# A gather pass with one register load a step and eight record buffers, and a scatter pass whose VectorE builds the one-hot first and reads its ramp and dots from PSUM

## The chip, the cores and the metric

The kernel runs on one core of a Trainium2 chip. The metric is the device time of one execution in microseconds (us). A core has five engines: TensorE (PE in the profile), VectorE (DVE), ScalarE (ACT), GpSimd (POOL) and SyncE (SP); a "q" behind a name is the engine's sequencer, which issues DMAs.

## The reference

Two message-passing layers run over one graph of 12,500 nodes (160 features each: 64 scalars and 32 vectors of 3) and 200,000 edges (`src`, `dst`), each behind a layer norm and a ReLU, each added to its input. Cut to the core:

```python
# layer 0 (h = relu(layernorm(x))): gather at src, sum at dst
weight = silu(edge_attr_10 @ W_fc1) @ W_fc2              # 192 per edge: w0, w1, w2, w3
gs, gv = x1s[src], x1v[src]                              # x1 = a linear map of h
mid = concat(w0*gs*e_s, w3*dot(gv, e_v)/sqrt(3), w1*gs*e_v, w2*gv*e_s)   # 384 per edge
agg = segment_sum(mid, dst)
# layer 1: gather at dst, sum at src
w0, w1, w2, w3, w4 = split(relu(edge_attr_64 @ W_fc1) @ W_fc2)           # 224 per edge
xs, xv = s[dst], v[dst]
tp = concat(w0*xs, w3*dot(xv, sh1), w1*xs*sh1, w2*xv, w4*cross(xv, sh1))
agg = segment_sum(tp, src)
```

The edges come sorted by `dst`.

## The kernel before

The work goes through stages with a barrier between them. First it counts and ranks the edges and writes an edge record of 12 words (destination, place in source order, source, directions). `group_table` then makes groups of edges: 880 of 256 edges by destination (`ng`) and 488 of 512 by source (`ng1`), each within one block of 128 nodes. It leaves a table of four integers for each group in SBUF, `ints`: first edge, first node, the block to store to when the group is a block's last one (0: nothing is stored), and a fourth that was zero.

**Gather pass** (`edges_gnn0`, 440 steps of two groups, 512 edges in 4 tiles of 128). In a step, SyncE loads the records (`ids`, L1423) and the transposed attributes (`eT`, L1424) of both groups; ScalarE casts the source indices (L1453); GpSimd issues four indirect DMAs that gather 128 rows of x1 each into `gath` (L1441); TensorE makes the edge weights (L1587 into `h`, L1593 into `w`); VectorE builds the one-hot of the destination (L1532, against a ramp 0..127 that lies in PSUM), the dots (L1543) and the message (L1549 to L1560); ScalarE scales the gathered rows (L1461) and spreads parts of the message (L1472); TensorE sums the message by the one-hot (L1577), two steps later; VectorE adds each group's sum to a running accumulator (L1514); SyncE stores it (L1408), conditionally. All of these buffers were four deep, and the loop was unrolled four times. The message of a step frees its buffers.

**Scatter pass** (`to_source_order`, 440 steps). SyncE loads records, edge features and the 128 node rows of the block. VectorE makes places and the one-hot (`make_places`: `local` L1676, `hot` L1683, `past` L1688, `at` L1694); TensorE transposes the one-hot (L1826) and the features (L1835), and picks the node rows by it into PSUM `nps` (L1859); ScalarE copies them to `near` (L1761); VectorE takes dots from them (`inner`, L1705 and L1711); TensorE's second layer leaves the weights in `wps` (L1882), and VectorE multiplies (`products`, L1725 to L1734). One product, `w1x`, is transposed (L1871 into `xps`), mixed by TensorE (L1894 into `yps`) and copied out by ScalarE (`take_mixed`, L1796). GpSimd scatters the finished rows of 1,300 bytes to their places in source order with four indirect DMAs a step (L1931). `row`, `ids` and the loads are eight deep: SyncE loads step i when the rows of step i-8 are out.

**Second edge pass** (`edges_gnn1`, 488 steps of one group). SyncE loads 650 KB of rows (L1986) and stores accumulators (L1975); ScalarE (L1999) and VectorE (L2026 to L2040) finish the message; TensorE sums (L2058); VectorE accumulates (L2016).

Every engine runs its own program in the order in which it is written, and waits on semaphores (`wait_ge`). `load_ints` makes SyncE read table entries from SBUF into registers (L57). `shifted(i, u, k, by)` gives another step's index and buffer. `settle` is a semaphore bump behind a wait.

Of the kernel before, what the change touches and what calls it, by code (L numbers as in the profile page):

```python
# [7 lines left out]
ALU = mybir.AluOpType  # L8
# [12 lines left out]
LN_EPS = 1e-5  # L21
OUT_OF_BOUNDS = 1 << 20
# [454 lines left out]
def group_table(nc, C, stage, count, nb, n_edges, size, ng, meta_dram, table, ints):  # L477
# [5 lines left out]
    with ctx:  # L483
# [27 lines left out]
        def _(dve):  # L511
# [34 lines left out]
            nc.vector.memset(ints[:, :, 3], 0).then_inc(ints_ready, 1)  # L546
            dve.wait_ge(ints_ready, 5)
# [817 lines left out]
def edges_gnn0(nc, C, unsorted, turned, turned_a, rec, rec_a, x1, table, ints, Wn, ng, agg):  # L1365
# [4 lines left out]
    U = UNROLL  # L1370
    n = ng // 2
    ctx = ExitStack()
    with ctx:
# [4 lines left out]
        gath = [a.sb(f"gath{i}", [P, TILES, D]) for i in range(U)]  # L1378
# [8 lines left out]
        acc = [a.sb(f"acc{i}", [P, 2, AGG0]) for i in range(U)]  # L1387
# [4 lines left out]
        gath_in = [a.sem(f"gath_in{i}") for i in range(U)]  # L1392
        acc_out = [a.sem(f"acc_out{i}") for i in range(U)]
# [5 lines left out]

        @block.sync  # L1400
        def _(sp):
            def store(i, u):

                sp.wait_ge(acc_ready, i * 2 + 2)
                settle(sp, C)
                found = load_ints(nc, mybir.EngineType.SP, ints[0:1, bass.ds(i * 2, 2), 2], [agg.shape[0] - 1] * 2)
                for h in range(2):
                    sp.dma_start(agg[bass.ds(found[h], 1), :, :].rearrange("g p f -> p (g f)"), acc[u][:, h, :],  # L1408
                                 cond=found[h] != 0).then_inc(acc_out[u], 16)

            def run(attributes, records):
                def step(i, u, k):
                    if not before(i, 5):
                        store(i - 5, (u - 5) % U)

# [9 lines left out]
                loop_pairs(sp, n, step, peel=2, step=U)  # L1425
            either(sp, unsorted, lambda: run(turned_a, rec_a), lambda: run(turned, rec))
            for i in range(n - 5, n):
                store(i, i % U)
            for u in range(U):
                sp.wait_ge(acc_out[u], 32 * (n // U))  # L1430

        @block.gpsimd
        def _(pool):
            def step(i, u, k):

                if not before(i, U):
                    pool.wait_ge(msg_ready, i - (U - 1))
                pool.wait_ge(src_ready, i + 1)
                settle(pool, C)
                for j in range(TILES):  # L1440
                    pool.indirect_dma_start(  # L1441
                        out=gath[u][:, j, :], out_offset=None, in_=x1,
                        in_offset=bass.IndirectOffsetOnAxis(ap=src[u][:, j:j + 1], axis=0)).then_inc(gath_in[u], 16)
# [3 lines left out]
        def _(act):  # L1447
            def take_sources(i, u, k):

                act.wait_ge(in_[u], k * 64 + 64)  # L1450
                if not before(i, U):
                    act.wait_ge(gath_in[u], k * (16 * TILES))
                nc.scalar.copy(src[u][:, :], ids[u][:, :, R_SRC]).then_inc(src_ready, 1)  # L1453

            def scale(i, u, k):

                act.wait_ge(gath_in[u], (k + 1) * (16 * TILES))
                if not before(i, 2):
                    act.wait_ge(msg_ready, i - 1)
                for j in range(TILES):  # L1460
                    last_ = nc.scalar.activation(gsc[u % 2][:, j, :], gath[u][:, j, :], ACT.Copy, scale=ids[u][:, j, R_EA:R_EA + 1])  # L1461
# [21 lines left out]
            def step(i, u, k):  # L1483
                if not is_last(i, n):
                    take_sources(*shifted(i, u, k, 1))
                if not before(i, 1):
                    scale(*shifted(i, u, k, -1))
                hidden(i, u, k)
                if not before(i, 1):
                    spread(*shifted(i, u, k, -1))  # L1490
            take_sources(0, 0, 0)
            loop_pairs(act, n - U, step, peel=1, step=U)
# [6 lines left out]
        def _(dve):  # L1499
            nc.vector.memset(acc[U - 1][:, :, :], 0.0).then_inc(zeroed, 1)  # L1500
# [4 lines left out]
            def add_group(i, u, k, h):  # L1505


                if h == 0 and not before(i, U):
                    dve.wait_ge(acc_out[u], k * 32)
# [3 lines left out]
                prev = acc[u][:, 0, :] if h else acc[(u - 1) % U][:, 1, :]  # L1513
                nc.vector.scalar_tensor_tensor(acc[u][:, h, :], prev, table[:, 2, bass.ds(i * 2 + h, 1)],  # L1514
                                               aps[h][:, 0:AGG0], ALU.mult, ALU.add).then_inc(acc_ready, 1)

            def step(i, u, k):
# [8 lines left out]
                if not before(i, 2):  # L1526
                    add_group(*shifted(i, u, k, -2), 0)
# [6 lines left out]
                if not before(i, 2):  # L1534
                    add_group(*shifted(i, u, k, -2), 1)
                dve.wait_ge(gath_in[u], (k + 1) * (16 * TILES))
                gs = gath[u][:, :, 0:MS]
                gv = gath[u][:, :, MS:D].rearrange("p j (c f) -> p j c f", c=3)
# [63 lines left out]
def to_source_order(nc, C, unsorted, feat, feat_a, rec, rec_a, mixed, table, ints, Wn, ng, n_edges, rows_b):  # L1602
# [6 lines left out]
    with ctx:  # L1609
# [19 lines left out]
        xps, yps = a.ps("x"), a.ps("y")  # L1629
# [6 lines left out]
        dots_ready, dot_ready, row_ready, padded, pad_out = (  # L1636
            a.sem(s) for s in ("dots_ready", "dot_ready", "row_ready", "padded", "pad_out"))
# [3 lines left out]
        def _(sp):  # L1641
# [4 lines left out]
            def run(features, records):  # L1646
                def step(i, u, k):
# [3 lines left out]
                    limits = [rec.shape[0] - G, mixed.shape[0] - P, mixed.shape[0], 0]  # L1651
# [12 lines left out]
        def _(dve):  # L1664
# [3 lines left out]
                .then_inc(padded, 1)  # L1668

            def make_places(i, u, k):  # L1670
# [12 lines left out]
                nc.vector.tensor_tensor(hot[v][:, :, :], bcast(C["node_ramp"][:, :], 1, TILES), bcast(local[v][:, :], 2, P),  # L1683
# [15 lines left out]
            def inner(i, u, k):  # L1699
# [5 lines left out]
                nc.vector.tensor_tensor(dots[:, :, :, :], vectors(v), bcast(ids[u][:, :, R_SH:R_SH + 3], 3, MV), ALU.mult)\  # L1705
# [450 lines left out]
```

## Time and profile before

| | |
|---|---|
| median of 3 runs | 8175.86 us (8175.76 to 8176.56) |
| profiled execution, own time | 8154.78 us |
| its span (first to last instruction) | 8152.8 us |
| busy share of the span | PE 88%, DVE 77%, ACT 59%, POOL 48% |
| GpSimd's first to last indirect DMA, gather pass | 1230.2 to 3631.9 us |
| the same, scatter pass | 4156.2 to 6554.2 us |

The rest of the span is the sorting ahead of the gather pass, the node stages between the passes and after the last one. Busy shares leave out waits and the issuing of DMAs. Durations come from the one profiled execution, which took 21 us less than the median.

### The profile page before, as it was taken

The page shows a single profiled execution, that of the slowest core. Times are in us where ns is not written, and L with a number is a line of the kernel's source. Part 1 is how long each engine was busy: PE and PEld are TensorE (multiplying, and loading weights), DVE is VectorE, ACT ScalarE, POOL GpSimd, SP SyncE. Part 2 cuts the span into 40 slices and gives each one's busy share as a digit, 9 for nine tenths or more (in the row PEclk, how much of TensorE's full clock was granted, in tenths as well). Part 3 has the DMA queues.
Part 4 walks back from the last instruction along what each step waited for, and adds up shares of the span by engine and source line. Part 5 has one row for each costly group of instructions (what it writes and reads, how often), then busy time and mean ns, then how long its engine had stood idle before and what let it go on. Part 6 is the DMA issues. An engine that isn't in the chain of part 4 may idle for free. (4 is left out here: it accounts for less than half of the span.)

```text
span 8152.8 us, 178404 instructions
## 1 busy us (share of the span) xinstructions
PE 7161.1 (88%) x30300; PEld 4669.9 (57%) x30300; DVE 6311.8 (77%) x17113; ACT 4798.1 (59%) x19030; POOL 3880.2 (48%) x4034
## 2 busy tenths in 40 slices
PE   5884699999999999989978888888888889999997
PEld 1110235555555555548867777777777744555556
DVE  6997677888888888854457777777777789999995
ACT  0595116777777777753334444444444479999993
POOL 0000237777777777742257777777777710000002
PEclk9999999999999999985589999999999999999999
DMA  0002222233333333363345555555555467777778
GB/s 15 4 0 91 65 69 68 74 74 76 77 78 78 80 83 83 84 62 117 116 135 178 178 176 176 174 171 175 168 171 165 116 193 248 250 251 250 248 245 264
DMA packets 1133110, 1085.51 MB, mean 133 GB/s; under 512 B 419394, under 2 KB 1040742, under 8 KB 1132350
## 3 DMA queue, kind: packets, MB, share of 16 engines
q1 hardware_dynamic: 938958, 630.55, 27.7%
q0 software_dynamic: 194096, 454.39, 18.3%
q14 instruction: 43, 0.35, 0.0%
q8 instruction: 13, 0.21, 0.0%
HBM read 724.70 MB, written 622.82 MB: 165 GB/s over the span
## 5 line engine op out<-in xcount | busy, mean ns | idle before, releaser
L1931 POOL DMA_INDIRECT rows_by_source<-route_row,route_at x1760 | 1857.1, 1055 | 586.4 <-issue 541.6
L1441 POOL DMA_INDIRECT edge_gath<-x,edge_src x1760 | 1753.8, 996 | 667.8 <-issue 548.6
L2058 PE MATMUL edge_a<-edge_row,edge_hot 128*128 128x384 f32 x3904 | 1332.2, 494 | 84.3 <-ACT edge_row L1999 76.0
L1999 ACT ACTIVATE edge_row<-edge_row 128x32 f32<-128x32 f32 x5856 | 1272.4, 308 | 140.6 <-DMA edge_row<-rows_by_source 135.9
L1577 PE MATMUL edge_a<-edge_msg,edge_hot 128*128 128x384 f32 x3520 | 1279.1, 507 | 0.7 <-DVE edge_acc L1514 0.7
L2058 PEld LDWEIGHTS edge_a<-edge_row,edge_hot 128*128 128x128 f32 x3904 | 702.7, 189 | 713.3 <-issue 272.9
L1577 PEld LDWEIGHTS edge_a<-edge_msg,edge_hot 128*128 128x128 f32 x3520 | 644.9, 193 | 711.8 <-issue 317.9
L1472 ACT ACTIVATE edge_msg<-edge_ws,edge_ids 128x64 f32<-128x64 f32 x3520 | 882.4, 335 | 2.2 <-DVE edge_ws L1549 2.2
L1349 POOL DMA_DIRECT2D out<-node_out x98 | 53.0, 540 | 1533.9 <-DVE node_out L1287 1531.9
L1882 PE MATMUL route_w<-all_fc,route_hid 128*128 128x224 f32 x3520 | 739.5, 353 | 0.0
L1593 PE MATMUL edge_w<-all_fc,edge_hid 100*128 100x192 f32 x3520 | 682.1, 337 | 64.3 <-ACT edge_hid L1480 59.1
L1593 PEld LDWEIGHTS edge_w<-all_fc,edge_hid 100*128 100x128 f32 x3520 | 576.0, 191 | 273.6 <-ACT edge_hid L1480 250.1
L1725 DVE TENSOR_TENSOR route_w1x<-route_w,route_near 128x256 f32<-128x256 f32 x440 | 186.9, 425 | 600.5 <-PE route_w L1882 600.4
L1826 PE MATMUL route_t<-all_ident,route_hot 128*128 128x128 f32 x1760 | 277.3, 280 | 419.9 <-DVE route_hot L1683 419.9
L1882 PEld LDWEIGHTS route_w<-all_fc,route_hid 128*128 128x128 f32 x3520 | 632.8, 190 | 0.2
L1461 ACT ACTIVATE edge_scaled<-edge_gath,edge_ids 128x160 f32<-128x160 f32 x1760 | 607.6, 416 | 1.9 <-DMA edge_gath<-x,edge_src 1.9
L1754 ACT ACTIVATE route_hid<-route_f 128x256 f32<-128x256 f32 x440 | 168.7, 383 | 705.4 <-PE route_f L1847 705.4
L1859 PE MATMUL route_n<-route_node,route_hotT 128*128 128x160 f32 x3520 | 552.1, 300 | 0.0
L1514 DVE SCALAR_TENSOR_TENSOR edge_acc<-edge_acc,all_table,edge_a 128x384 f32<-128x384 f32 x880 | 533.4, 606 | 18.0 <-PE edge_a L1577 17.7
L1587 PE MATMUL edge_h<-edge_eT,all_fc 10*100 10x512 f32 x880 | 491.3, 638 | 21.2 <-DMA edge_eT<-in_ea10T 21.2
L1553 DVE TENSOR_TENSOR edge_msg<-edge_w,edge_scaled 128x256 f32<-128x256 f32 x440 | 186.8, 424 | 412.4 <-ACT edge_scaled L1461 411.6
L1453 ACT CAST edge_src<-edge_ids 128x4 int32<-128x4 f32 x440 | 86.5, 196 | 711.8 <-DMA edge_eT<-in_ea10T 711.7
(280 smaller groups left out, 13963.2 us busy)
## 6 DMA issues: line engine op xcount, KB each, us to landing
edge_row<-rows_by_source SPq DMA_DIRECT2D x488, 650.0 KB
agg<-edge_acc SPq DMA_DIRECT2D x1368, 192.0 KB
route_node<-mixed SPq DMA_DIRECT2D x880, 80.0 KB
route_feat<-in_feat SPq DMA_DIRECT2D x880, 64.0 KB
node_agg<-agg SPq DMA_DIRECT2D x196, 192.0 KB
edge_gath<-x,edge_src POOLq DMA_INDIRECT x1760
rows_by_source<-route_row,route_at POOLq DMA_INDIRECT x1760
mixed<-node_mixed POOLq DMA_DIRECT2D x98, 176.0 KB
```

The lines of the kernel that those rows point to most:

```text
L1441: pool.indirect_dma_start(out=gath[u][:, j, :], out_offset=None, in_=x1, in_offset=bass.IndirectOffsetOnAxis(ap=src[u][:, j:j + 1], axis=0 ...
L1461: last_ = nc.scalar.activation(gsc[u % 2][:, j, :], gath[u][:, j, :], ACT.Copy, scale=ids[u][:, j, R_EA:R_EA + 1])
L1472: last_ = nc.scalar.activation(msg[u % 2][:, j, 96 * (c + 1):96 * (c + 1) + MS], ws[u % 2][:, j, :], ACT.Copy, scale=ids[u][:, j, R_EA + 1 ...
L1514: nc.vector.scalar_tensor_tensor(acc[u][:, h, :], prev, table[:, 2, bass.ds(i * 2 + h, 1)], aps[h][:, 0:AGG0], ALU.mult, ALU.add).then_inc ...
L1577: last_ = nc.tensor.matmul(aps[h][:, 0:AGG0], hot[v][:, 2 * h + j, :], msg[v][:, 2 * h + j, :], start=j == 0, stop=j == 1)
L1587: nc.tensor.matmul(hps[0:H0, :], Wn["fc1_0"][0:ATTR0, :], eT[u][:, :], start=True, stop=True).then_inc(fc1, 1)
L1593: last_ = nc.tensor.matmul(wps[v][:, j * W_STRIDE:j * W_STRIDE + WN0], hid[0:H0, j * P:(j + 1) * P], Wn["fc2_0"][0:H0, :], start=True, sto ...
L1859: last_ = nc.tensor.matmul(nps[:, j * W_STRIDE:j * W_STRIDE + D], hotT[v][:, j * P:(j + 1) * P], node[u][:, j // 2, :], start=True, stop=True)
L1882: last_ = nc.tensor.matmul(wps[:, j * W_STRIDE:j * W_STRIDE + WN1], hid[v][:, (j // 2) * P:(j // 2 + 1) * P], Wn["fc2_1"][:, (j % 2) * WN1 ...
L1931: pool.indirect_dma_start(out=rows_b, out_offset=bass.IndirectOffsetOnAxis(ap=at[u][:, j:j + 1], axis=0), in_=row[u][:, j, :], in_offset=N ...
L1999: last_ = nc.scalar.activation(triple(u, YSH)[:, j, c, :], row[u][:, j, B_Y:B_Y + MV], ACT.Copy, scale=direction(u, c, c + 1)[:, j, :])
L2058: last_ = nc.tensor.matmul(aps[u][:, 0:AGG1], hot[v][:, j, :], row[u][:, j, B_W2V:WIDE], start=j == 0, stop=j == TILES - 1)
```

## The change

`group_table` fills the fourth integer with the store target of an earlier group: 12 groups earlier in the gather pass, 6 in the second edge pass (`LATE0`, `LATE1` steps of 6). So one register load a step gives SyncE all that it needs.

In the gather pass SyncE now loads the records of a step first and then stores the accumulators of six steps before (five before the change). `ids`, `eT` and `src` get eight buffers, gathered rows and accumulators stay at four (`SLOTS`); the loop is unrolled eight times; ScalarE casts the sources two steps ahead, not one. In the second edge pass SyncE also loads first and stores afterwards.

In the scatter pass VectorE copies the ramp to PSUM once; the one-hot reads it there. `inner` reads the picked rows from `nps` instead of `near`, so the next pick also waits for `dots_ready`. A step begins with `make_places` and goes on with `products`. `yps` moves into the PSUM tile of `xps`; so `turn_products` waits for `y_out` of the step before, and `mix_products` no longer does.

```diff
+LATE0, LATE1 = 6, 6
@@ group_table
-            nc.vector.memset(ints[:, :, 3], 0).then_inc(ints_ready, 1)
+            nc.vector.memset(ints[:, 0:behind, 3], 0).then_inc(ints_ready, 1)
+            nc.vector.tensor_copy(ints[:, behind:ng, 3], wide[0:1, 3, 0:ng - behind]).then_inc(ints_ready, 1)
@@ edges_gnn0
-    U = UNROLL
+    U, SLOTS = LONG_UNROLL, 4
-        gath = [a.sb(f"gath{i}", [P, TILES, D]) for i in range(U)]
+        gath = [a.sb(f"gath{i}", [P, TILES, D]) for i in range(SLOTS)]
-        acc = [a.sb(f"acc{i}", [P, 2, AGG0]) for i in range(U)]
+        acc = [a.sb(f"acc{i}", [P, 2, AGG0]) for i in range(SLOTS)]
                 def step(i, u, k):
-                    if not before(i, 5):
-                        store(i - 5, (u - 5) % U)
-
+                    limits = [rec.shape[0] - G, C["blocks"] * P, agg.shape[0] - 1, agg.shape[0] - 1]
                     if not before(i, U):
                         sp.wait_ge(msg_ready, i - (U - 1))
                         sp.wait_ge(spread_ready, i - (U - 1))
                         settle(sp, C)
-                    found = load_ints(nc, mybir.EngineType.SP, ints[0:1, bass.ds(i * 2, 2), 0], [rec.shape[0] - G] * 2)
+                    found = load_ints(nc, mybir.EngineType.SP, ints[0:1, bass.ds(i * 2, 2), :].rearrange("o g w -> o (g w)"),
+                                      limits * 2)
                     for h in range(2):
-                        at = found[h]
+                        at = found[4 * h]
                         sp.dma_start(ids[u][:, 2 * h:2 * h + 2, :], group_rows(records, at)).then_inc(in_[u], 16)
                         sp.dma_start(eT[u][:, h * G:(h + 1) * G], attributes[:, bass.ds(at, G)]).then_inc(in_[u], 16)
+                    if not before(i, LATE0):
+
+                        sp.wait_ge(acc_ready, (i - LATE0) * 2 + 2)
+                        settle(sp, C)
+                        for h in range(2):
+                            store((u - LATE0) % SLOTS, h, found[4 * h + 3])
...
-                if not is_last(i, n):
-                    take_sources(*shifted(i, u, k, 1))
+                if not (isinstance(i, int) and i >= n - 2):
+                    take_sources(*shifted(i, u, k, 2, U))
@@ to_source_order
-        xps, yps = a.ps("x"), a.ps("y")
+        xps, ramp_ps = a.ps("x"), a.ps("ramp")
+        yps = xps[:, 2 * P:2 * P + TILES * MV]
+            nc.vector.tensor_copy(ramp_ps[:, 0:P], C["node_ramp"][:, :]).then_inc(ramp_ready, 1)
-                nc.vector.tensor_tensor(hot[v][:, :, :], bcast(C["node_ramp"][:, :], 1, TILES), bcast(local[v][:, :], 2, P),
+                nc.vector.tensor_tensor(hot[v][:, :, :], bcast(ramp_ps[:, 0:P], 1, TILES), bcast(local[v][:, :], 2, P),
                                         ALU.is_equal).then_inc(hot_ready, 1)
-                nc.vector.tensor_tensor(dots[:, :, :, :], vectors(v), bcast(ids[u][:, :, R_SH:R_SH + 3], 3, MV), ALU.mult)\
+                gathered = nps[:, :].rearrange("p (j f) -> p j f", j=TILES)[:, :, MS:D].rearrange("p j (c f) -> p j c f", c=3)
+                nc.vector.tensor_tensor(dots[:, :, :, :], gathered, bcast(ids[u][:, :, R_SH:R_SH + 3], 3, MV), ALU.mult)\
             def step(i, u, k):
+                make_places(i, u, k)
                 if not before(i, 2):
                     products(*shifted(i, u, k, -2, U))
-                make_places(i, u, k)
@@ to_source_order, TensorE: pick
                     pe.wait_ge(near_ready, i)
+                    pe.wait_ge(dots_ready, i)
@@ turn_products
-                    pe.wait_ge(xev, i)
+                    pe.wait_ge(y_out, i)
@@ mix_products
-
-                if not before(i, 1):
-                    pe.wait_ge(y_out, i)
@@ edges_gnn1, SyncE
-                first = load_ints(nc, mybir.EngineType.SP, ints[0:1, bass.ds(i, 1), 0], limits[0:1])[0]
-                sp.dma_start(row[u][:, :, 0:ROW_B], group_rows(rows_b, first, G1)).then_inc(in_[u], 16)
+                found = load_ints(nc, mybir.EngineType.SP, ints[0:1, bass.ds(i, 1), :].rearrange("o g w -> o (g w)"), limits)
+                sp.dma_start(row[u][:, :, 0:ROW_B], group_rows(rows_b, found[0], G1)).then_inc(in_[u], 16)
+                if not before(i, LATE1):
+
+                    sp.wait_ge(acc_ready, i - LATE1 + 1)
+                    settle(sp, C)
+                    store((u - LATE1) % U, found[3])
```

How the instructions stand on SyncE in the loop of the gather pass, one step from the kernel before (TENSOR_LOAD is the register load, `agg<-edge_acc` a store):

```order
L57 TENSOR_LOAD all_ints
L1408 REGISTER_ALU x2
L1408 ISA
L1408 DMA agg<-edge_acc 128x384
L1417 REGISTER_ALU
L57 ISA
L57 TENSOR_LOAD all_ints
L1423 ISA
L1423 DMA edge_ids<-records 128x24
L1424 REGISTER_ALU
L1424 DMA edge_eT<-in_ea10T 10x256
```

And in the changed kernel, the same stretch of the same loop (lines are those of the changed file):

```order
L58 TENSOR_LOAD all_ints
L1424 ISA
L1424 DMA edge_ids<-records 128x24
L1425 REGISTER_ALU
L1425 DMA edge_eT<-in_ea10T 10x256
L1428 ISA
L1410 REGISTER_ALU x2
L1410 ISA
L1410 DMA agg<-edge_acc 128x384
```

The stores have moved from ahead of the loads to behind them, and the second register load is gone. (Loads and stores come twice in a step, once for each group.)

VectorE in the scatter pass, one step of the kernel before (products of step i-2, places and one-hot of step i, dots of step i-1):

```order
L1725 TENSOR_TENSOR route_w1x<-route_w,route_near 128x256
L1729 TENSOR_TENSOR route_row<-route_w,route_near 128x4x64
L1730 TENSOR_TENSOR route_row<-route_w,route_near 128x4x96
L1732 TENSOR_TENSOR route_row<-route_w,route_near 128x4x96
L1734 TENSOR_TENSOR route_row<-route_w,route_dot 128x4x32
L1676 TENSOR_TENSOR route_local<-route_ids,all_table 128x4
L1683 TENSOR_TENSOR route_hot<-all_node_ramp,route_local 128x512
L1688 TENSOR_SCALAR route_past<-route_local 128x4
L1694 TENSOR_TENSOR route_at<-route_past,route_ids 128x4
L1705 TENSOR_TENSOR route_dots<-route_near,route_ids 128x384
L1711 TENSOR_REDUCE route_dot<-route_dots 128x128
```

And of the changed kernel:

```order
L1692 TENSOR_TENSOR route_local<-route_ids,all_table 128x4
L1699 TENSOR_TENSOR route_hot<-route_ramp,route_local 128x512
L1704 TENSOR_SCALAR route_past<-route_local 128x4
L1710 TENSOR_TENSOR route_at<-route_past,route_ids 128x4
L1742 TENSOR_TENSOR route_w1x<-route_w,route_near 128x256
L1746 TENSOR_TENSOR route_row<-route_w,route_near 128x4x64
L1747 TENSOR_TENSOR route_row<-route_w,route_near 128x4x96
L1749 TENSOR_TENSOR route_row<-route_w,route_near 128x4x96
L1751 TENSOR_TENSOR route_row<-route_w,route_dot 128x4x32
L1722 TENSOR_TENSOR route_dots<-route_n,route_ids 128x384
L1728 TENSOR_REDUCE route_dot<-route_dots 128x128
```

The four instructions of the places stand ahead of the five products now, and the one-hot and the dots read `route_ramp` and `route_n`, which are PSUM tiles.

## Rows read from the trace of the kernel before

**Rows 1.** Busy time by window; columns in the first line, us, x instructions.

```profile
core 0: us, PE busy (x) PEld busy (x) DVE busy (x) ACT busy (x) POOL busy (x), PEclk, DMA share, GB/s
1300.00:3300.00 2000.00, 1968.81 (x6719) 1114.15 (x6718) 1659.86 (x4107) 1449.68 (x5227) 1487.53 (x1494) 0.99 0.31 78
4200.00:6500.00 2300.00, 1923.26 (x13496) 1833.55 (x13494) 1669.68 (x4639) 1048.93 (x2954) 1780.48 (x1687) 1.00 0.56 170
6600.00:7900.00 1300.00, 1248.15 (x3663) 658.43 (x3663) 1266.29 (x3663) 1194.04 (x5497) 0.00 (x0) 1.00 0.79 249
```

**Rows 2.** Windows for L1532 alone: busy us (x count), clock, DMA share, GB/s.

```profile
1300.00:3300.00 2000.00, 255.13 (x373) 0.99 0.31 78
...
3500.00:3640.00 140.00, 13.72 (x20) 0.84 0.73 50
```

**Rows 3.** Waits, 1300 to 3300: who <- whom, us in total, times, longest.

```profile
ACT edge_src L1453 <- DMA edge_eT<-in_ea10T: 549.2, 372, 2.8
...
POOL edge_gath L1441 <- ACT edge_src L1453: 35.9, 41, 3.2
```

**Rows 4.** Timeline, gather pass: start, us, engine line op tiles [idle <-releaser].

```profile
2400.14 0.60 DVE L1514 SCALAR_TENSOR_TENSOR edge_acc<-edge_acc,all_table,edge_a 128x384 f32<-128x384 f32 x1
...
2404.83 0.68 DVE L1532 TENSOR_TENSOR edge_hot<-edge_ramp,edge_local 128x512 f32<-128x512 f32 x1
2404.88 0.94 POOL L1441 DMA_INDIRECT edge_gath<-x,edge_src  x1 [0.30 <-issue]
2405.04 0.31 SPq L1424 DMA_DIRECT2D edge_eT<-in_ea10T  x1
...
2405.19 1.10 PE L1587 MATMUL edge_h<-edge_eT,all_fc 10*100 10x512 f32 x2
...
2405.95 0.55 DVE L1543 TENSOR_TENSOR edge_dots<-edge_gath,edge_ids 128x384 f32<-128x384 f32 x1
2406.13 1.19 POOL L1441 DMA_INDIRECT edge_gath<-x,edge_src  x1 [0.30 <-issue]
...
2406.62 0.20 ACT L1453 CAST edge_src<-edge_ids 128x4 int32<-128x4 f32 x1 [1.37 <-DMA edge_eT<-in_ea10T]
...
2408.13 0.42 DVE L1553 TENSOR_TENSOR edge_msg<-edge_w,edge_scaled 128x256 f32<-128x256 f32 x1 [0.80 <-ACT edge_scaled L1461]
...
2410.30 1.10 PE L1587 MATMUL edge_h<-edge_eT,all_fc 10*100 10x512 f32 x2
...
2410.67 0.60 DVE L1514 SCALAR_TENSOR_TENSOR edge_acc<-edge_acc,all_table,edge_a 128x384 f32<-128x384 f32 x1
```

**Rows 5.** Timeline of one step of the scatter pass.

```profile
5015.94 0.69 DVE L1683 TENSOR_TENSOR route_hot<-all_node_ramp,route_local 128x512 f32<-128x512 f32 x1
5016.17 1.31 POOL L1931 DMA_INDIRECT rows_by_source<-route_row,route_at  x1 [0.30 <-issue]
...
5016.78 0.63 PE L1826 MATMUL route_t<-all_ident,route_hot 128*128 128x128 f32 x4 [0.88 <-DVE route_hot L1683]
...
5017.46 0.38 PE L1871 MATMUL route_x<-all_ident,route_w1x 128*128 128x128 f32 x2
...
5019.39 0.42 DVE L1725 TENSOR_TENSOR route_w1x<-route_w,route_near 128x256 f32<-128x256 f32 x1 [1.38 <-PE route_w L1882]
...
5020.08 1.25 PE L1859 MATMUL route_n<-route_node,route_hotT 128*128 128x160 f32 x8
...
5021.96 0.27 ACT L1796 COPY route_row<-route_y 128x128 f32<-128x128 f32 x1
...
5022.22 0.63 PE L1826 MATMUL route_t<-all_ident,route_hot 128*128 128x128 f32 x4 [0.88 <-DVE route_hot L1683]
```

**Rows 6.** One line each: min/median/max ns, first and last start us.

```profile
L1441 POOL DMA_INDIRECT edge_gath<-x,edge_src x1760: 940/946/1332, 1230.2 to 3631.9; - x196
...
L1931 POOL DMA_INDIRECT rows_by_source<-route_row,route_at x1760: 971/973/1396, 4156.2 to 6554.2; - x196
```

**Rows 7.** Groups by line: x count, busy us, mean ns, idle us before.

```profile
L1688 DVE TENSOR_SCALAR route_past<-route_local 128x4 f32<-128x4 f32 x440 | 71.4, 162 | 0.0
```

More of the change, by code:

```diff
@@ L474, in _, with group_table @@
             nc.vector.tensor_tensor(place_i[:, :], place[:, :], padding[:, :], ALU.add).then_inc(stored, 1)
-def group_table(nc, C, stage, count, nb, n_edges, size, ng, meta_dram, table, ints):
+def group_table(nc, C, stage, count, nb, n_edges, size, ng, behind, meta_dram, table, ints):
     cols = -(-ng // P)
@@ L1391, in edges_gnn0 @@
         in_ = [a.sem(f"in{i}") for i in range(U)]
-        gath_in = [a.sem(f"gath_in{i}") for i in range(U)]
-        acc_out = [a.sem(f"acc_out{i}") for i in range(U)]
+        gath_in = [a.sem(f"gath_in{i}") for i in range(SLOTS)]
+        acc_out = [a.sem(f"acc_out{i}") for i in range(SLOTS)]
         fc1, act1, w_ready, scaled = (a.sem(s) for s in ("fc1", "act1", "w_ready", "scaled"))
@@ L1434, in step @@
             def step(i, u, k):
-                if not before(i, U):
-                    pool.wait_ge(msg_ready, i - (U - 1))
+                if not before(i, SLOTS):
+                    pool.wait_ge(msg_ready, i - (SLOTS - 1))
                 pool.wait_ge(src_ready, i + 1)
@@ L1505, in add_group @@
             def add_group(i, u, k, h):
-                if h == 0 and not before(i, U):
-                    dve.wait_ge(acc_out[u], k * 32)
+                at = u % SLOTS
+                if h == 0 and not before(i, SLOTS):
+                    dve.wait_ge(acc_out[at], rounds(u, k) * 32)
                 dve.wait_ge(summed, i * 2 + h + 1)
@@ L1795, in take_mixed @@
                     act.wait_ge(out_done[u], k * (16 * TILES))
-                nc.scalar.copy(row[u][:, :, B_Y:B_Y + MV], yps[:, 0:TILES * MV].rearrange("p (j f) -> p j f", j=TILES)).then_inc(y_out, 1)
+                nc.scalar.copy(row[u][:, :, B_Y:B_Y + MV], yps.rearrange("p (j f) -> p j f", j=TILES)).then_inc(y_out, 1)
             def step(i, u, k):
@@ L1967, in _, with store @@
         def _(sp):
-            limits = [rows_b.shape[0] - G1, agg.shape[0] - 1]
-            def store(i, u):
-                sp.wait_ge(acc_ready, i + 1)
-                settle(sp, C)
-                to = load_ints(nc, mybir.EngineType.SP, ints[0:1, bass.ds(i, 1), 2], limits[1:2])[0]
+            limits = [rows_b.shape[0] - G1, C["blocks"] * P, agg.shape[0] - 1, agg.shape[0] - 1]
+            def store(u, to):
                 sp.dma_start(agg[bass.ds(to, 1), :, :].rearrange("g p f -> p (g f)"), acc[u][:, :], cond=to != 0)\
@@ L1978, in step @@
             def step(i, u, k):
-                if not before(i, 6):
-                    store(i - 6, (u - 6) % U)
                 if not before(i, U):
@@ L2109, in program @@
             turn_attributes(nc, C, attr0_a, turned_a, cols)
-        for i, name, size, m in ((0, "dst", G, ng), (1, "src", G1, ng1)):
-            group_table(nc, C, f"groups_{name}", counts[1 - i], nb, n_edges, size, m, meta[i], tables[i], ints[i])
+        for i, name, size, m, behind in ((0, "dst", G, ng, 2 * LATE0), (1, "src", G1, ng1, LATE1)):
+            group_table(nc, C, f"groups_{name}", counts[1 - i], nb, n_edges, size, m, behind, meta[i], tables[i], ints[i])
         before_gnn0(nc, C, A["x"], A["attr"], Wn, nb, x1, base)
```

72 lines of the change are left out of this document (39 added, 33 removed).

## The prediction

> **What bounds the kernel now.** I read the busy time by stage first [rows 1], because a share over the whole span mixes stages with different limits. The change touches three: the gather pass (1230 to 3640 us), the scatter pass (4137 to 6555) and the second edge pass (6571 to 7957). In the gather pass TensorE is busy 98%, in the second edge pass VectorE 97%; in the scatter pass nobody is: TensorE 84%, GpSimd 77%, VectorE 73%. There the end is set by a ring of waits, not by a full engine.
>
> *Gather pass.* The one-hot instruction runs once a step. 373 of them in 2,000 us make 5.36 us a step, and 20 in the last 140 us make 7.0 [rows 2]. The waits [rows 3] say what is late: ScalarE waits 549.2 us for the loads of the records, in nearly every step. The timeline shows the ring that this makes [rows 4]. VectorE's second accumulation starts at 2400.14; SyncE has waited for it before it stores and only then loads; its last load is issued at 2405.04; ScalarE gets it at 2406.62, after 1.37 us of idling; the scaling behind that releases VectorE at 2408.13 (0.80 idle), which comes to the same accumulation of the step after next at 2410.67. That is 10.53 us for two steps without a gap, 5.27 a step. TensorE's own floor stands in the same rows: from 2405.19 to 2410.30, 5.11 us, a step without a wait shown on it.
>
> GpSimd is close behind. Its gather instruction takes 0.94 us at least, and 0.30 of issue follow, so four need 4.98 or more. But not every one takes 0.94. The one at 2404.88 runs beside the one-hot at 2404.83, which reads its ramp from PSUM, and takes 0.94; the one at 2406.13 starts while VectorE multiplies two tiles of SBUF (L1543, from 2405.95 to 2406.50) and takes 1.19. It ends 0.82 us after that instruction does.
>
> *Scatter pass.* Here [rows 5] the stretched one is GpSimd's at 5016.17, 1.31 us against 0.97, beside the one-hot L1683, which reads its ramp from SBUF and ends at 5016.63, 0.85 us earlier. The ring: one-hot to 5016.63; transposes at 5016.78 (TensorE had idled 0.88); weights ready and first product at 5019.39 (VectorE had idled 1.38); products, places, the next one-hot; transposes at 5022.22. Both engines wait for each other, 5.44 us a step. GpSimd never waits on a semaphore, yet keeps the same pace: its first start to its last are 2398.0 us for 440 steps, 5.45 a step [rows 6]. My reading is that it is faster than the ring and is held back in each step by the one-hot.
>
> **The change, part by part.** The sum is made against the profiled execution: 8154.78 us, of which the span is 8152.8. The median of the runs is 8175.86, 21 us above it; the differences below are carried over to that.
>
> *One-hot first (scatter).* The transposes of a step no longer wait for the products of two steps before. The 0.88 idle of TensorE goes, which leaves 5.44 - 0.88 = 4.56 us of its own work. A new wait takes some of that back: x and y now share a PSUM tile, so the transposes of w1x wait until ScalarE has copied y out. In [rows 5] pick starts at 5020.08 and takes 1.25, so it ends at 5021.33; the y copy ends at 5022.23, 0.90 later, held behind the copy of near. The transposes in front of w1x take 0.68 (5016.78 to 5017.46). The new wait is then about 0.90 + 0.1 - 0.68 = 0.3 us, and TensorE's step 4.9. Queued behind it are the second layer and the mix, and VectorE's products wait for the former. VectorE's step is 5.44 - 1.38 = 4.06 plus a wait of under 1 us for near, since its dots come behind the products. Dots from the gather's PSUM tile make the next pick wait for them, which is most of a step away. I cost these three waits at nothing more: 4.9 lies below what GpSimd needs.
>
> *Ramp and dots from PSUM (scatter).* By the 2404.88 row of the gather pass a one-hot with its ramp in PSUM does not stretch GpSimd. Without the stretch GpSimd's step is 5.45 - (1.31 - 0.97) = 5.11. That is then the slowest of the three, so the pass goes from 5.45 to 5.11 or 5.12: 0.33 x 440 = **-145 us**. It can't be more than 0.34 x 440 = -150.
>
> A rule speaks against the whole of this. L1688 (0.16 us, once a step [rows 7]) stays in SBUF on both sides. In the stretched instruction at 5016.17 I see no share of it: the end of the one-hot explains the 0.34. The Trainium skill, "SBUF — State Buffer", section "Who interferes with whom", says that a tensor_scalar can go into a mode in which VectorE takes the port pair that it shares with GpSimd, and that whoever comes first blocks the other for its whole instruction. By that, up to 0.16 us a step stays, 71 us, and the total would be 7996; no run here shows it alone, since L1688 has run right behind the one-hot so far.
>
> *One register load and eight ids buffers (gather).* SyncE loads first and stores afterwards, and may load as soon as the message of eight steps before is done; ScalarE takes the indices two steps ahead. The 549.2 us wait goes. What comes next is TensorE at 5.11, and GpSimd at 4.98 plus what the two-input instructions of VectorE (L1543, L1555), which are not changed, still add. As long as TensorE sets the pace, GpSimd has 0.13 a step for that. I take 5.15 for both, near TensorE's floor since its row is the nearest: 0.21 x 410 steps = **-86 us**; bounds are 0 (GpSimd at 5.36 as now) and 0.25 x 410 = -103.
>
> The late stores are hidden: the store of step i-6 is now issued in SyncE's step i, but SyncE runs ahead, since its wait for the accumulation paces it as before, and an accumulator is needed again only four steps (20 us) later. In the last 20 or so steps the gathers are slow themselves, at 7.0 us a step. Taking indices two steps ahead lets more of them overlap: bounds 0 and 20 x 1.9 = -38; I take **-20**, the middle, as the rows do not say whether transfer or wait binds.
>
> *Second edge pass.* VectorE has only 1300 - 1266.29 = 33.7 us left idle [rows 1]. Earlier loads can win at most that. The register load in front of each row load now fetches four values instead of one, so loads may come later too: I bound that by the same 34 us and take **0**. The tables cost one more small copy each, some 1 us.
>
> Sum: -145 - 86 - 20 + 1 = -250, so **7926 us**.
>
> **The rivals.** (a) *The gather pass stays with GpSimd.* If it is late enough that VectorE's L1543 starts the moment a gather lands, each step's L1543 falls on the start of a later gather and stretches it; GpSimd then keeps 5.3 to 5.4 and the first 86 are lost: 8012. For it: the 1.19 row, in the same place of every step shown. Against: in 2,000 us GpSimd waited for indices for 35.9 us [rows 3], so it now keeps up with a ring of 5.27, and without VectorE waiting for it. (b) *The scatter ring only shortens in part*, because L1688 falls on the start of a scatter instruction in each step and stretches it by its own 0.16 us: 0.16 x 440 = 71 of the 145 are lost, 7997. (This is the mechanism that the page on SBUF states.) A y copy that makes TensorE wait 0.7 instead of 0.3 would cost about the same. (c) *Slower.* One mechanism: the y copy stands behind hidden and near on ScalarE, and turn_products waits for it in front of the second layer. TensorE's step is 4.56 plus that wait. The gains outside the scatter pass are 106 us, 0.24 a step; so the kernel gets slower from a step of 5.45 + 0.24 = 5.69 on, a wait of 1.13 us instead of 0.3. With 1.5 it would be 8176 - 106 + 0.61 x 440 = 8338. The 0.90 in the rows is against it. (d) *The change does nothing*: the rings are symptoms, and GpSimd, contiguous in both passes, was the bound all along with stretches that stay: 8176.
>
> **How the numbers follow.** Forecast 0.60, its own range 7850 (all upper bounds: -150 - 103 - 38 - 34) to 7970. (a) 0.20, (b) 0.13, (c) 0.03, (d) 0.04. The range 7850 to 8030 holds the forecast, (a) and most of (b). A measurement of this kernel can tell about 0.2% (16 us) from no change. Faster: forecast, (a), (b), a little of (d), 0.94; same 0.03; slower 0.03.
>
> **What would show it.** Scatter pass: the one-hot at 5.11 us a step; every scatter instruction of GpSimd at 0.97; TensorE's 0.88 and VectorE's 1.38 idles gone or moved; SyncE still waiting for the scattered rows. Gather pass: the wait of ScalarE for the records near 0; TensorE at 5.11 to 5.2 a step; SyncE's waits at the stores unchanged in kind. Second edge pass within 34 us of now. It is wrong if GpSimd's instructions still show 1.2 to 1.3 us in the scatter pass, if TensorE idles over 0.7 us a step in front of the w1x transposes, or if VectorE waits for gathers in most steps.

## The result, and the profile after

The changed kernel takes 7883.08 us (median of 4 runs, 7880.51 to 7893.33) against 8175.81 us: a ratio of 0.9645, 95% interval 0.9628 to 0.9661. A second run of both on another occasion gave 0.9664 (0.9650 to 0.9678). The forecast was 7926 us (7850 to 8030), 250 us less than before; measured are 293.

The stages answer to [rows 1]; the columns are as there, and the windows lie in the same three passes.

```profile
core 0: us, PE busy (x) PEld busy (x) DVE busy (x) ACT busy (x) POOL busy (x), PEclk, DMA share, GB/s
1300.00:3300.00 2000.00, 2000.00 (x7052) 1190.57 (x7051) 1773.66 (x4307) 1516.73 (x5483) 1512.48 (x1567) 1.00 0.35 82
4200.00:6200.00 2000.00, 1827.63 (x12541) 1710.25 (x12540) 1590.13 (x4308) 936.87 (x2744) 1522.67 (x1566) 1.00 0.62 182
6340.00:7640.00 1300.00, 1251.50 (x3675) 660.97 (x3674) 1272.53 (x3676) 1197.84 (x5513) 0.00 (x0) 1.00 0.83 250
```

In the gather pass TensorE now has no idle time at all: 2000.00 of 2000. In the scatter pass no engine is full by this view, as before. The one-hot of the gather pass, which runs once a step, counts the steps, as in [rows 2]:

```profile
1300.00:3300.00 2000.00, 271.18 (x392) 1.00 0.35 82
3380.00:3520.00 140.00, 13.77 (x20) 0.82 0.87 53
```

392 steps in 2,000 us make 5.10 us a step, where there were 373. In the last 140 us there are 20 steps, as many as before. The waits of the gather pass [rows 3], all engines but SyncE:

```profile
POOL edge_gath L1452 <- issue: 487.7, 1567, 1.0
ACT edge_hid L1491 <- PE edge_h L1600: 483.3, 392, 1.2
PEld edge_a L1590 <- issue: 306.4, 392, 0.8
DVE edge_hot L1545 <- PE edge_a L1590: 220.6, 391, 0.6
```

The 549.2 us in which ScalarE waited for records are gone. ScalarE and VectorE now wait for TensorE, and TensorE for nobody. The timeline of one such step, beside [rows 4]:

```profile
2405.17 1.10 PE L1600 MATMUL edge_h<-edge_eT,all_fc 10*100 10x512 f32 x2
2405.67 0.95 POOL L1452 DMA_INDIRECT edge_gath<-x,edge_src  x1 [0.31 <-issue]
2406.74 0.41 DVE L1568 TENSOR_TENSOR edge_msg<-edge_ws,edge_ids 128x256 f32<-128x256 f32 x1
2406.92 1.05 POOL L1452 DMA_INDIRECT edge_gath<-x,edge_src  x1 [0.30 <-issue]
...
2410.28 1.10 PE L1600 MATMUL edge_h<-edge_eT,all_fc 10*100 10x512 f32 x2
```

TensorE begins its next step after 5.11 us. One of GpSimd's four instructions still starts while VectorE multiplies two tiles of SBUF, now L1568 (L1555 before), and takes 1.05 instead of 0.95. Four by 0.95 or 1.05 and four issues of 0.30 make 5.10: GpSimd just keeps up, and waits for no other engine either, since 1512.48 us busy and 487.7 of issue fill its 2,000 us. Which of the two sets the step is seen in the kernel before: of its steps 60 to 380, 84 take 5.11 us from one first matmul (L1587) to the next and none takes less. So 5.11 is TensorE's floor. GpSimd's own four would take 5.00, and the lengthening adds what is missing: over steps 60 to 400, 26.4 us at 259 instructions in this trace, with 8.5 us of longer gaps, and 35.4 us at 340 instructions in a second trace of the same kernel.

The scatter pass: the row of the page for GpSimd's instruction (count, busy us, mean ns, idle before it), and the same line's minimum, median and maximum with its first and last start, beside [rows 6]:

```profile
L1946 POOL DMA_INDIRECT rows_by_source<-route_row,route_at x1760 | 1712.5, 973 | 579.3 <-issue 510.7
...
L1946 POOL DMA_INDIRECT rows_by_source<-route_row,route_at x1760: 972/973/1008, 4039.7 to 6287.8; - x196
```

No instruction is lengthened any more: at most 1.008 us, where the maximum was 1.396. First start to last are 2248.1 us, 5.11 a step, where they were 2398.0. The count of one-hots shows what the other engines could do: in the first 150 us, while the eight row buffers fill, and later.

```profile
4045.00:4195.00 150.00, 21.12 (x31) 1.00 0.65 195
4500.00:6000.00 1500.00, 202.56 (x293) 1.00 0.62 184
```

31 in 150 us are 4.84 us a step; 293 in 1,500 are 5.12. So the ring without GpSimd runs at 4.8 to 4.9, and GpSimd slows it to its own pace. In the timeline of that early stretch the new wait for the y copy stands in front of the w1x transposes, 0.39 us long:

```profile
4062.10 0.60 PE L1843 MATMUL route_t<-all_ident,route_hot 128*128 128x128 f32 x4
4063.30 0.41 PE L1889 MATMUL route_x<-all_ident,route_w1x 128*128 128x128 f32 x2 [0.39 <-ACT route_row L1813]
...
4067.04 0.60 PE L1843 MATMUL route_t<-all_ident,route_hot 128*128 128x128 f32 x4
```

### The profile page after: what moved, and what is told of

Read it like the earlier page. It is cut to its first block and busy times, and to the rows that moved or that the text cites. A ratio compares the mean times of both kernels' runs of the same rounds, so it can differ in the third digit from the quotient of the medians.

```text
span 7891.7 us, 175528 instructions
## 1 busy us (share of the span) xinstructions
PE 7161.1 (91%) x30300; PEld 4735.5 (60%) x30300; DVE 6391.1 (81%) x17116; ACT 4752.6 (60%) x19030; POOL 3682.2 (47%) x4034
## 5 line engine op out<-in xcount | busy, mean ns | idle before, releaser
L1946 POOL DMA_INDIRECT rows_by_source<-route_row,route_at x1760 | 1712.5, 973 | 579.3 <-issue 510.7
L1452 POOL DMA_INDIRECT edge_gath<-x,edge_src x1760 | 1700.6, 966 | 602.9 <-issue 543.5
L1606 PEld LDWEIGHTS edge_w<-all_fc,edge_hid 100*128 100x128 f32 x3520 | 603.5, 192 | 144.8 <-ACT edge_hid L1491 30.1
L1606 PE MATMUL edge_w<-all_fc,edge_hid 100*128 100x192 f32 x3520 | 654.1, 329 | 22.2 <-ACT edge_hid L1491 22.2
L1491 ACT ACTIVATE edge_hid<-edge_h 100x512 f32<-100x512 f32 x440 | 262.5, 596 | 537.7 <-PE edge_h L1600 537.7
L1545 DVE TENSOR_TENSOR edge_hot<-edge_ramp,edge_local 128x512 f32<-128x512 f32 x440 | 304.3, 692 | 247.0 <-PE edge_a L1590 246.3
L1877 PEld LDWEIGHTS route_n<-route_node,route_hotT 128*128 128x128 f32 x3520 | 493.1, 191 | 0.0
L1778 ACT COPY route_near<-route_n 128x640 f32<-128x640 f32 x440 | 304.6, 692 | 307.0 <-PE route_n L1877 302.8
```

Source lines behind the costliest of these rows:

```text
L1452: pool.indirect_dma_start(out=gath[u % SLOTS][:, j, :], out_offset=None, in_=x1, in_offset=bass.IndirectOffsetOnAxis(ap=src[u][:, j:j + 1] ...
L1606: last_ = nc.tensor.matmul(wps[v][:, j * W_STRIDE:j * W_STRIDE + WN0], hid[0:H0, j * P:(j + 1) * P], Wn["fc2_0"][0:H0, :], start=True, sto ...
L1877: last_ = nc.tensor.matmul(nps[:, j * W_STRIDE:j * W_STRIDE + D], hotT[v][:, j * P:(j + 1) * P], node[u][:, j // 2, :], start=True, stop=True)
L1946: pool.indirect_dma_start(out=rows_b, out_offset=bass.IndirectOffsetOnAxis(ap=at[u][:, j:j + 1], axis=0), in_=row[u][:, j, :], in_offset=N ...
```

## The experiments

In the table a pass is measured in the profiled execution, from the first start of its one-hot (in the second edge pass the one that reads the node ramp) to the last, in us. "Tail" is the mean of the last 25 steps of the gather pass. The scatter pass ends with a drain that the one-hot doesn't show: from its last start to the first one-hot of the second edge pass there are 38 to 40 us in the kernels whose scatter pass has the old order, and 49 in the others, whose VectorE has run ahead of GpSimd.

| kernel | span | gather pass | tail | scatter pass | second edge pass | ratio to before (95%) |
|---|---|---|---|---|---|---|
| before | 8152.8 | 2409.1 | 7.17 | 2394.8 | 1382.9 | |
| before, again | 8179.9 | 2414.0 | 7.01 | 2393.5 | 1399.0 | 1.0004 (0.9994 to 1.0014) |
| new order only | 8091.6 | 2420.1 | 7.28 | 2294.9 | 1399.4 | 0.9897 (0.9880 to 0.9913) |
| PSUM operands only | 8185.6 | 2419.1 | 7.16 | 2393.7 | 1399.7 | 0.9998 (0.9988 to 1.0008) |
| loads only | 8033.3 | 2294.7 | 6.66 | 2394.6 | 1374.2 | 0.9844 (0.9827 to 0.9860) |
| changed | 7891.7 | 2295.7 | 6.73 | 2233.0 | 1379.6 | 0.9645 (0.9628 to 0.9661) |
| changed, again | 7889.7 | 2298.5 | 6.85 | 2231.9 | 1385.8 | 0.9664 (0.9650 to 0.9678) |
| ramp in SBUF | 7915.5 | 2294.1 | 6.65 | 2278.7 | 1368.1 | 0.9710 (0.9693 to 0.9726) |
| dots from SBUF | 7898.7 | 2292.0 | 6.57 | 2250.8 | 1379.7 | 0.9683 (0.9667 to 0.9699) |
| stores first | 7892.8 | 2302.3 | 6.98 | 2232.2 | 1378.0 | 0.9660 (0.9644 to 0.9676) |
| four buffers | 7870.2 | 2296.1 | 6.83 | 2233.0 | 1369.6 | 0.9637 (0.9621 to 0.9653) |
| old second pass | 7890.3 | 2297.9 | 6.85 | 2232.1 | 1386.1 | 0.9670 (0.9657 to 0.9683) |
| padding spread | 7844.0 | 2254.4 | 5.11 | 2232.4 | 1381.9 | 0.9612 (0.9597 to 0.9627) |
| four buffers, padding spread | 7832.9 | 2251.3 | 5.11 | 2232.3 | 1377.3 | 0.9597 (0.9584 to 0.9610) |

**The kernel before, again.** Nothing is edited.

> The kernel before, unchanged, for a second trace of it. The medians differ by 293 us, the two profiled spans only by 261. If the 21 us by which the profiled execution of before lay under its median are chance of an execution, a second profile shows 8173 to 8177 and says in which stage the 21 us lie; if profiling itself shortens it, the profile shows 8155 again while the timed runs stay at 8176.

The profile's span is 8179.9, the median 8178.75. So the first profile was a short execution by chance (the timed runs of this kernel reach from 8146 to 8186 us): 16 of the 27 us between the two spans lie in the second edge pass (1382.9 against 1399.0), 5 in the gather pass, 6 behind the second edge pass. The scatter pass repeats to 1.3 us. Against this second trace the changed kernel's span is 288 us shorter, near the 293 of the medians. The row of its page for the scatter instruction, to hold the next ones against:

```profile
L1931 POOL DMA_INDIRECT rows_by_source<-route_row,route_at x1760 | 1856.9, 1055 | 585.3 <-issue 541.7
```

**New order only.**

```diff
             def step(i, u, k):
+                make_places(i, u, k)
                 if not before(i, 2):
                     products(*shifted(i, u, k, -2, U))
-                make_places(i, u, k)
```

> The kernel before with one edit: in the scatter pass the places and the one-hot come ahead of the products. Ramp and dots stay in SBUF, y in its own bank. My theory (the ring is opened, but GpSimd's instructions that start beside the one-hot or the dots are still lengthened): if starts fall evenly, the one-hot adds 4/5.2 x 0.56^2/2 = 0.12 and the dots 4/5.2 x 0.42^2/2 = 0.07 us a step to GpSimd's 5.11, so 5.30 a step and 8176 - 0.15 x 440 = 8110. Rival 1, the ring alone was the bound and the lengthening is immaterial: 5.11 a step, 8026. Rival 2, the lengthened GpSimd instruction alone set the pace: 5.44 a step, 8176.

Measured 8091.22 us, 85 less than before. The scatter pass runs at 5.26 a step, close to the 5.30 that even starts would give. The row of the page:

```profile
L1931 POOL DMA_INDIRECT rows_by_source<-route_row,route_at x1760 | 1774.9, 1008 | 579.2 <-issue 506.0
```

The idle time is the same 579 us as in the changed kernel, 0.305 an instruction and the start: GpSimd waits for nobody. Its busy time is 1774.9 - 1712.5 = 62.4 us longer than there, and the pass is 2294.9 - 2233.0 = 61.9 longer. By the starts in the trace, 159 instructions that begin under the one-hot are lengthened by more than 0.05 us, by 0.33 on average, and 38 under the dots by 0.21. Rival 2 is out, and so is the first one's claim that this costs nothing.

**PSUM operands only.** The changed scatter pass with the two lines of the step in the old order; everything else as before.

> The kernel before with the other half of the scatter pass's change: ramp and dots from PSUM, y in the bank of x, but the old order (products first). My theory: the ring of one-hot, transposes, second layer and products stays, 5.44 a step, GpSimd's instructions all take 0.97 and it idles 0.33 a step: 8176, within 15. Rival (the lengthened GpSimd instruction sets the pace): 5.11 a step, 8026.

Measured 8171.51 us, no difference. The row of the page, and the two waits of the ring (4200 to 6500 us):

```profile
L1933 POOL DMA_INDIRECT rows_by_source<-route_row,route_at x1760 | 1711.9, 973 | 729.5 <-issue 673.9
```

```profile
DVE route_w1x L1729 <- PE route_w L1887: 573.2, 422, 1.5
...
PE route_t L1830 <- DVE route_hot L1686: 375.9, 421, 1.0
```

GpSimd's instructions have become as short as in the changed kernel, 145.0 us less in all, and its idle time has grown by 144.2 (729.5 against 585.3 before). VectorE and TensorE still wait for each other as long as in the kernel before (576.9 and 376.0 us in the same window there). So the ring alone sets 5.44 a step, and GpSimd with its lengthened instructions is a second limit below it, 5.26 by the run with the new order alone. (In the kernel before GpSimd shows 5.45 because it runs in step with the ring, so that one of its four instructions falls under the one-hot in nearly every step: 436 of 440.) Neither edit gives the whole: 85 us and nothing apart, about 150 together.

**Loads only.** The changed kernel with the scatter pass of before.

> The changed kernel with the scatter pass of before: only the tables and SyncE's order and buffers in the gather pass and the second edge pass are changed. By the two traces: gather pass -113, second edge pass -5, so 8058. Rival: what is unaccounted between the medians (293) and the traces (261) lies in the gather pass or the second edge pass; then 8026.

Measured 8041.62 us (134 less than before), between the two numbers. Its gather pass is that of the changed kernel to 1 us; its second edge pass (1374.2) is short, which belongs to the spread seen there.

**The operands of the scatter pass, one by one.** In the changed kernel the one-hot's ramp, and in another kernel the rows for the dots, come from SBUF again:

```diff
-                nc.vector.tensor_tensor(hot[v][:, :, :], bcast(ramp_ps[:, 0:P], 1, TILES), bcast(local[v][:, :], 2, P),
+                nc.vector.tensor_tensor(hot[v][:, :, :], bcast(C["node_ramp"][:, :], 1, TILES), bcast(local[v][:, :], 2, P),
```

```diff
-                nc.vector.tensor_tensor(dots[:, :, :, :], gathered, bcast(ids[u][:, :, R_SH:R_SH + 3], 3, MV), ALU.mult)\
+                nc.vector.tensor_tensor(dots[:, :, :, :], vectors(v), bcast(ids[u][:, :, R_SH:R_SH + 3], 3, MV), ALU.mult)\
```

> The changed kernel with one operand put back: the scatter pass's one-hot reads its ramp from SBUF again (order and dots as changed). My theory: GpSimd is the bound, and a one-hot under which a scatter instruction starts lengthens it; in the run with the new order alone 159 instructions were lengthened so by 0.33 us on average, 52 us. So 7883 + 52 = 7935, the pass at 5.23 us a step. Rival (only the order counts): 7883.

> The changed kernel with the other operand put back: the dots read the picked rows from the SBUF copy again. My theory: as for the one-hot, 38 instructions by 0.21 us in the run with the new order alone, 8 us: 7891. Rival (the picture of starts shifts once the one-hot is out of the way, and the dots catch as many starts as chance gives, 0.07 us a step): 7914.

The rows of the page, first of the ramp in SBUF:

```profile
L1946 POOL DMA_INDIRECT rows_by_source<-route_row,route_at x1760 | 1758.5, 999 | 578.9 <-issue 509.3
```

and of the dots from SBUF:

```profile
L1946 POOL DMA_INDIRECT rows_by_source<-route_row,route_at x1760 | 1731.0, 984 | 578.8 <-issue 524.5
```

GpSimd is busy 46.0 and 18.5 us longer than in the changed kernel, and the passes are 45.7 and 17.8 longer (136 instructions by 0.34, 85 by 0.22). The ramp is as expected; of the dots more starts were caught than in the run with the new order alone, and fewer than chance gives, so that expectation was low and its rival high. The medians are 7928.88 and 7909.89; the second lies nearer to the rival's 7914 than to 7891.

**What broke the ring of the gather pass: order or depth?** The old order with eight buffers and sources two steps ahead:

```diff
+                    found = load_ints(nc, mybir.EngineType.SP, ints[0:1, bass.ds(i * 2, 2), :].rearrange("o g w -> o (g w)"),
+                                      limits * 2)
+                    if not before(i, LATE0):
+                        sp.wait_ge(acc_ready, (i - LATE0) * 2 + 2)
...
+                            store((u - LATE0) % SLOTS, h, found[4 * h + 3])
                     if not before(i, U):
                         sp.wait_ge(msg_ready, i - (U - 1))
```

and the new order with four buffers and sources one step ahead:

```diff
-    U, SLOTS = LONG_UNROLL, 4
+    U, SLOTS = UNROLL, 4
...
-                    take_sources(*shifted(i, u, k, 2, U))
+                    take_sources(*shifted(i, u, k, 1, U))
```

> The changed kernel with SyncE's old order in the gather pass: one register load, then the wait for the accumulation of six steps before and its stores, then the loads; eight buffers and sources taken two steps ahead stay. If the depth breaks the ring: loads still come two to three steps ahead of their use, 7883. If the order does: gather pass back at 5.37 a step, 7883 + 113 = 7996.

> The changed kernel with the old depth in the gather pass: four buffers, sources taken one step ahead, unrolled four times; the one register load and loads ahead of the stores stay. If the order alone breaks the ring: the loads are gated by the message of four steps before, some 1.5 us earlier than the accumulation they waited for, and two stores and a register load (over 1 us) no longer stand ahead of them, more than the 1.37 us that ScalarE waited: TensorE's 5.11 a step, 7883. If the depth is needed: 5.37 a step, 7996.

Measured 7895.23 and 7872.01 us. In both the mean step (40 to 400) is 5.107 us. Either edit alone breaks the ring, so the two theories were no alternatives: each is enough. Both runs keep the one register load a step and stores of six steps before, though; whether these alone would do wasn't tried. ScalarE's waits (1300 to 3300), first with the stores first:

```profile
ACT edge_src L1464 <- DMA edge_eT<-in_ea10T: 419.5, 392, 1.5
ACT edge_hid L1491 <- PE edge_h L1600: 13.0, 64, 0.4
```

and then with four buffers:

```profile
ACT edge_hid L1491 <- PE edge_h L1599: 484.3, 392, 1.2
```

With the stores first ScalarE still waits for the records in each step, 419.5 us in all (549.2 in [rows 3]), and it costs nothing: it waits for the records of a step two ahead, with time to spare, and the sum of its waits is the same in both kernels to some 50 us. The wait in [rows 3] was part of a ring because what came behind it was due at once.

**The second edge pass.** SyncE's program of before in that pass of the changed kernel, beside the changed kernel again.

> The changed kernel, unchanged, beside the next three on the same chip: 0.9645 of before again.

> The changed kernel with the second edge pass's SyncE put back (stores first, two register loads of one value). Traces so far: the pass lasts 1383, 1399, 1399 and 1400 us with the old order, 1368 to 1380 with the new one. If the new order is the reason: the pass lasts some 1399 and the kernel 20 us longer than the changed one. If that is chance of the executions: no difference.

7892.54 against 7886.82 us, ratios 0.9670 and 0.9664 with intervals that overlap; the passes last 1386.1 and 1385.8. So the edit is not worth the 20 us; a few us can't be told. What varies in this pass is how long VectorE waits for its row loads: 47.5 us in the second trace of before, 26.2 in the changed kernel, 17.4 in the shortest pass. Without these waits the pass lasts 1350 to 1354 us in every trace. With the old order it lasted 1383 to 1400 us in five executions, with the new one 1368 to 1386 in nine; why the loads come later in some of them is open.

**The last steps of the gather pass.** There are more group slots than the edges fill. The groups left over begin where the edges end, so the last steps gather for padding edges, and all of these had one zero row as their source. The edit gives them 128 rows:

```diff
-              "src": padded(np.asarray(inputs["src"]), e_pad, nb * P),
+              "src": np.concatenate([np.asarray(inputs["src"]), (nb * P + np.arange(e_pad - e) % P).astype(inputs["src"].dtype)]),
```

> The changed kernel with one constant changed: the 704 or so padding edges have as sources the 128 zero rows behind the nodes in turn, not all the first of them, so the last 25 steps of the gather pass read 128 rows and not one. If it is the one row that makes these steps slow: they go from 6.7 to 5.1 us, 7883 - 40 = 7843. If they are slow for another reason (stores, records): 7883.

Measured 7845.85 us. The count of one-hots in the last 140 us:

```profile
3340.00:3480.00 140.00, 18.68 (x27) 1.00 0.29 75
```

27 steps, 5.11 a step to the end, where the changed kernel makes 20; the DMA share in this stretch falls from 0.87 to 0.29. It was the one row.

> The version that ought to beat both: the changed kernel with four buffers, sources taken one step ahead (as fast as the changed one in its run) and with the padding's sources spread. 7872 - 40 = 7832 if the one row makes the last steps slow, 7872 otherwise.

Measured 7834.34 us: 0.9597 (0.9584 to 0.9610), the fastest of this study, 49 us under the changed kernel's first median. It leads the eight buffers by 12 us. The intervals of the ratios overlap, but the runs themselves don't (7829 to 7837 against 7844 to 7847), so some of it is likely real. Where it comes from is open: by the two traces 3 us lie in the gather pass, 5 in the second edge pass and 3 behind it.

## Why the prediction was right, point by point

- *Scatter pass, -145.* Right in mechanism, and nearly in size: GpSimd's first start to last fell by 149.9 us, to 5.11 a step. The two halves that the prediction argued from rows are shown: a ring of 5.44 (PSUM operands only), and lengthened instructions that would hold GpSimd above 5.11 (new order only, ramp, dots). The bound of -150 was right for GpSimd's rows. The one-hot's own rows shrank by 161.8, of which 10 come back as drain.
- *TensorE's step of 4.9 with the y wait of 0.3.* Shown in the first steps: 4.94 from one transposes to the next, with a wait of 0.39. Whether the shared bank costs anything without GpSimd's limit wasn't tried.
- *L1688 (now L1704), 0.16 us a step, and rival (b).* GpSimd lost nothing to it: 44 of its instructions start under it, and none is lengthened. By the rule of the Trainium skill, "SBUF — State Buffer", section "Who interferes with whom", up to 71 us would have stayed; the runs don't bear that out in this direction (for the other one see the last section).
- *Gather pass, steady, -86.* Right in mechanism; the term was mis-sized. It took 5.15, above TensorE's floor; the steps take 5.107, the floor itself. From 5.369 (the mean of steps 40 to 400 in the trace of before) that is 0.26 by some 410 steps, -107, slightly over the bound of -103, which rested on the 5.36 of one window. That GpSimd would stay within TensorE's step was right, but not for the reason of a spare 0.13: its lengthening goes as far as TensorE's step lets it.
- *Gather tail, -20.* Wrong in size and reason: the middle of a range, taken since the rows didn't say whether transfer or wait binds. 7.0 to 7.2 a step became 6.7 to 6.85, 4 to 11 us. It was the transfers: with other rows to read, the same program runs the tail at the floor. That the gather pass as a whole (-106) came out near the measured -113 to -118 is partly luck: the steady part was taken too small and the tail too large.
- *Late stores hidden; two steps ahead.* Right, and more than was needed: with the new order, four buffers and one step ahead do as well.
- *Second edge pass, 0 (within 34).* Right within its bound: the run with the old program shows no gain of 20 us; a smaller one stays open.
- *Rival (a)*, GpSimd held by two-input instructions in each gather step: the mechanism did come up, at L1568 instead of L1543, for 318 of GpSimd's instructions, but by 0.106 on average, no more than fills TensorE's 5.107. *Rival (d)* and *rival (c)* are refuted by the rows above.
- *The sum.* 250 forecast, 293 by the medians: about 5 more in the scatter pass, 7 to 12 more in the gather pass (by the first or the second trace of before). The other 26 to 31 lie outside these two. Against the second trace of before, 19 of them are in the second edge pass (against the first, 3); spread of executions and a small gain of the new order there can't be told apart, and no run settles it further.

## What to carry to other kernels

Where two limits lie close together, as here a ring at 5.44 and a lengthened engine at 5.26, removing one of them may show nothing (the lengthening) or about half the gain (the ring); cost each limit apart and try both edits at once before one of them is thrown away. A long total of waits names no bound by itself: ask whether what comes behind the wait is due at once (the 549 us here were, the 419 us in the run with the stores first were not). Padding work is work: give it addresses that spread.

## What the hardware showed that was not expected

*VectorE and GpSimd hold each other up in both directions.* One of VectorE's instructions for the places in the changed kernel, L1704, takes 0.16 us, but up to 0.45 where it starts 0.5 to 0.8 us after a start of GpSimd's scatter; GpSimd's instruction keeps its 0.97.

```profile
4875.61 0.97 POOL L1946 DMA_INDIRECT rows_by_source<-route_row,route_at  x1 [0.31 <-issue]
4876.16 0.42 DVE L1704 TENSOR_SCALAR route_past<-route_local 128x4 f32<-128x4 f32 x1
```

Both end at 4876.58. Of those that start earlier or later in GpSimd's instruction nearly all take 0.16 to 0.23. In the kernel before, L1688 always started 0.1 to 0.5 us after GpSimd and was never lengthened. The rule of the Trainium skill named above says that whoever comes first blocks the other for its whole instruction; where GpSimd comes first, that holds here for the end of its instruction only.

*The lengthening has a fixed form.* In these traces a GpSimd instruction that starts under a VectorE instruction with two SBUF inputs, and is lengthened, ends 0.81 to 0.86 us after that instruction does; so it loses the VectorE instruction's remaining time less some 0.13 us. Under VectorE's instructions with one input in PSUM none of the 1760 in the changed scatter pass is lengthened by more than 0.04.

*Gathers of one row can hold up SyncE's loads.* In the changed kernel's last steps, where the gathers all read one row, SyncE's loads of the attributes and the records take up to 2.97 us to issue, where 0.31 to 0.38 are usual:

```profile
3461.43 0.36 SPq L1424 DMA_DIRECT2D edge_ids<-records  x1
3461.97 2.80 SPq L1425 DMA_DIRECT2D edge_eT<-in_ea10T  x1
3464.98 2.49 SPq L1424 DMA_DIRECT2D edge_ids<-records  x1
```

The one row is needed for this: with the padding spread the longest is 0.37. It is not enough: all six traces with eight buffers, loads ahead of the stores and the one row show 2.3 to 3.4 us, but those with the gather pass of before, with four buffers or with the stores first stay at 0.65 or less, though their last steps are as slow (6.8 to 7.3 us). What else takes part is open.
